# A graph network on one core: the batch aggregate of the first pair sweep goes through PSUM, and VectorE makes three of thirteen copies

### What does this kernel compute?

```python
D = jnp.abs(x[:, :, None, :] - x[:, None, :, :])
h = jnp.einsum('bijc,oc->bijo', D, W1) + b1
m = jnp.mean(h, axis=(0, 1, 2))
v = jnp.mean((h - m) ** 2, axis=(0, 1, 2))
h = (h - m) / jnp.sqrt(v + EPS) * g1 + be1
h = _leaky(h)
s = jnp.einsum('bijo,uo->biju', h, W2)[..., 0] + b2[0]
s = jnp.where(A_init > 0, s, NEG)
A = jax.nn.softmax(s, axis=-1)
y = jnp.einsum('bij,bjc->bic', A, x)
...
```

### What does the change do?

AGG moves from SBUF to PSUM, into the bank that holds XB, behind XB's 256 columns. The aggregation and the one-column copy ahead of it write there, and the copy to BAG reads there. VectorE makes the large copies of steps 1, 6 and 11 in place of 1 and 9; ScalarE makes ten instead of eleven.

```diff
-COPY_ON_DVE = (1, 9)
+COPY_ON_DVE = (1, 6, 11)
...
-        AGG = PT[:, 0, 4 * B:4 * B + 3]
...
         XB = PS[1][:, 0:N]
+        AGG = PS[1][:, N:N + 3]
```

### Where does the old version spend its time?

How to read it: one execution, slowest core, us unless ns; L and a number is a source line. 1 busy time by engine, 2 the same in 40 slices (tenths; PEclk the granted TensorE clock), 3 DMA queues, 4 the chain that set the end, 5 groups by cost and what they waited for, 6 DMA issues and landing times.

```text
span 2757.0 us, 51765 instructions
## 1 busy us (share of the span) xinstructions
PE 2127.2 (77%) x15816; PEld 961.7 (35%) x15816; DVE 2484.9 (90%) x3824; ACT 2282.8 (83%) x2613; POOL 1515.3 (55%) x1194
## 2 busy tenths in 40 slices
PE   3777777667777777777777777768999898999577
PEld 3666665212211122221122211123444444444366
DVE  5999998699999999999999999988889998999566
ACT  2777776779999999999999999977888888888366
POOL 4566665879889889888888988911111110110000
PEclk8999998889999999999999999989999999999689
DMA  3000000334444444443444444478899999998301
GB/s 98 26 29 29 29 27 13 161 137 168 169 167 175 166 164 170 163 174 160 174 168 165 175 163 167 167 280 319 314 326 325 329 330 321 328 325 296 130 23 38
DMA packets 156320, 488.28 MB, mean 177 GB/s; under 512 B 18528, under 2 KB 44192, under 8 KB 155872
## 3 DMA queue, kind: packets, MB, share of 16 engines
q1 hardware_dynamic: 148976, 474.02, 45.7%
q0 software_dynamic: 4688, 12.83, 1.3%
q10 hardware_dynamic: 2592, 0.66, 0.1%
HBM read 252.32 MB, written 235.13 MB: 177 GB/s over the span
## 4 chain that ended last, share of the span: by engine, by line
ACT 29%; issue 23%; PE 18%; DVE 18%; DMA 8%; ACTq 1%; POOL 1%; DVEq 1%
ACT ARENA L730 13%; ACT YG L741 7%; PE PSUM L1063 5%; PE PSUM L1006 5%; DVE SM L1379 4%; DMA STATS<-skew 4%; ACT YG L730 4%; DMA skew<-HT 4%; DVE ARENA L1228 3%; PE PSUM L1022 3%; ACT ARENA L753 2%; DVE YG L1287 2%; PE PSUM L1128 1%; DVE mx L1242 1%; ACT YG L769 1%
## 5 line engine op out<-in xcount | busy, mean ns | idle before, releaser
L583 POOL TENSOR_TENSOR ARENA<-HT 128x2048 f32<-128x2048 f32 x256 | 921.7, 3628 | 84.0 <-PE PSUM L1022 83.9
L1022 PE MATMUL PSUM<-ARENA,W1T 128*64 128x512 f32 x3072 | 750.0, 620 | 267.9 <-ACT YG L741 260.2
L730 ACT ACTIVATE ARENA<-ARENA 128x2048 f32<-128x2048 f32 x384 | 729.7, 1934 | 69.3 <-DVE ARENA L1366 62.9
L1379 DVE BATCH_NORM_STATS2 SM<-PSUM 128x6 f32<-128x512 f32 x1024 | 648.5, 684 | 53.2 <-PE PSUM L1022 47.5
L1022 PEld LDWEIGHTS PSUM<-ARENA,W1T 128*64 128x64 f32 x3072 | 194.2, 138 | 805.3 <-issue 677.5
L741 ACT ACTIVATE YG<-PSUM 128x1024 f32<-128x1024 f32 x352 | 365.5, 1038 | 1.9 <-DVE SM L1379 1.7
L1022 PE MATMUL PSUM<-YG,W1T 128*64 128x512 f32 x1024 | 250.7, 616 | 62.5 <-ACT YG L741 62.5
L1366 DVE TENSOR_TENSOR ARENA<-HT,PSUM 128x2048 f32<-128x2048 f32 x128 | 290.9, 2272 | 0.0
L583 POOL TENSOR_TENSOR YG<-HT 128x2048 f32<-128x2048 f32 x64 | 231.7, 3620 | 62.4 <-PE PSUM L1022 60.5
L605 POOL DMA_DIRECT2D skew<-HT x32 | 17.9, 559 | 428.7 <-ACT HT L801 428.7
L730 ACT ACTIVATE YG<-YG 128x2048 f32<-128x2048 f32 x128 | 245.0, 1922 | 0.0
(11 more groups left out here) (257 smaller groups left out, 4089.4 us busy)
## 6 DMA issues: line engine op xcount, KB each, us to landing
kept<-YG SPq DMA_DIRECT2D x416, 512.0 KB, 2.6
MN<-kept SPq DMA_DIRECT2D x224, 512.0 KB, 5.8
ARENA<-kept SPq DMA_DIRECT2D x192, 512.0 KB, 6.0
ARENA<-in_adj_dram SPq DMA_DIRECT2D x32, 256.0 KB, 2.7
STATS<-skew POOLq DMA_DIRECT2D x32, 256.0 KB, 6.5
resid<-YG SPq DMA_DIRECT2D x32, 128.0 KB, 1.7
masks<-MN SPq DMA_DIRECT2D x1, 4096.0 KB, 11.2
H<-masks SPq DMA_DIRECT2D x32, 128.0 KB, 4.9
```

Of the source, the lines that this page charges most:

```text
L583: pool.tensor_tensor(pairs(PD[k % RING]), ahead(b, k), here(b, k), ALU.subtract).then_inc(diff_pool, 1)
L730: act.activation(PD[k % RING], PD[k % RING], ACT.Abs).then_inc(abs_a, 1)
L1022: ins = pe.matmul(lane(phase, k)[half * MID:(half + 1) * MID, c * 512:(c + 1) * 512], W1T[:, :], split[:, 2 * c:2 * c + 2, half, :], start ...
L1379: ins = dve.bn_stats(BNS[:, k * 12 + i * 6:k * 12 + i * 6 + 6], lane(phase, k)[:, i * 512:(i + 1) * 512])
```

### How fast was the old version?

| | before |
|---|---|
| time, median of 3 runs | 2758.29 us (2753.2 to 2763.97) |
| the profiled execution | 2758.79 us, span 2757.0 us |
| TensorE matmul busy | 2127.2 us (77%) |
| VectorE busy | 2484.9 us (90%) |
| ScalarE busy | 2282.8 us (83%) |
| GpSimd busy | 1515.3 us (55%) |

### What happened to the run time?

| | before | after |
|---|---|---|
| time, median | 2757.54 us (2753.2 to 2763.97, 4 runs) | 2658.19 us (2652.99 to 2662.23, 4 runs) |
| the profiled execution | 2758.79 us, span 2757.0 us | 2652.99 us, span 2651.2 us |
| VectorE busy | 2484.9 us (90%) | 2424.0 us (91%) |
| ScalarE busy | 2282.8 us (83%) | 2246.6 us (85%) |
| GpSimd busy | 1515.3 us (55%) | 1509.6 us (57%) |

What follows compares the result with a forecast made beforehand. ScalarE and VectorE, both nearly full in the first pair sweep, were taken as the bound; 2.0 us times 31 batches is 62, plus perhaps 8 for the first held copy: 2758 - 70 = 2688 us, range 2668 to 2714.

Steps and rivals of the forecast that it cites:

- the direction: Whole kernel: faster by over 0.5% with chance 0.94, within 0.5% with 0.04, slower with 0.02.
- The reading of the small copy: First pair sweep: the SBUF-to-SBUF copy, median 2.75 us, is held until GpSimd lets go; from PSUM about 0.2 us.
- The part of the third large copy: Per batch, VectorE gains one large copy at a pitch of 1.12 us; ScalarE loses one of about 0.9 to 1.0.
- the sum: Whole kernel: 62 us from 31 batches plus perhaps 8 from the first copy, 2758 - 70 = 2688 us.
- 40.9 us: First pair sweep before the change: length of a batch, from small copies starting between 551.5 and 1820.0 us.
- 38.4 us of ScalarE's work: First pair sweep after the change: ScalarE's work per batch, with one large copy fewer.
- 2.0 us saved: First pair sweep: gain per batch, from about 40.9 to about 38.9 us; times 31 it is 62 us.
- Some 0.5 us of waits left: First pair sweep after the change: waits per batch between two balanced engines, giving a batch of about 38.9 us.
- Perhaps 8 more: First batch: extra gain of perhaps 8 us from the first small copy, which was held for 16.2 us.

### Why the direction was right and the size too small

**The main cause.** A VectorE copy of two values per partition, from SBUF to SBUF, was held in each of the 31 batches in which GpSimd was still subtracting: a median of 2.75 us, 16.20 us in the first. In all 31 it ended 0.02 to 0.03 us after a GpSimd subtraction did. ScalarE then stood idle until VectorE had made its next subtraction (1.60 us a batch, 14.98 us in the first). With the aggregate in PSUM the copy takes 0.15 us. This alone, with the large copies left where they were, brought the kernel to 2687.85 us, ratio 0.9738; the whole change gives 2658.19 us, ratio 0.9637. So about 70 of the 99 us come from the end of the hold and 30 from the third large copy. That the hold is the cause is shown: with the aggregate left in SBUF, the large copies at steps 1, 6 and 11, and the small copy split into two of one column (0.14 us each), the ratio is 0.9636. The clock that TensorE was granted does not explain it: before, it was 0.96 of full speed (2.4 GHz) in some stretches of 200 us between 600 and 1600 us and 0.99 in others, and a batch took 40.6 us in all of them; after, it was 1.00.

**The reading of the small copy was right in what mattered.** From one end (copy at 1217.75, GpSimd at 1217.73) and the spread from 0.17 to 16.2 us the prediction inferred that GpSimd held the copy, and that a copy out of PSUM would take about 0.2 us: 0.15 measured. It was too wide in saying that a copy from SBUF to SBUF is held: the one-column copy ahead of the aggregation took 0.15 us at 546.79, in a GpSimd run (539.01 to 549.81), in the trace of before already. The Trainium skill, SBUF: State Buffer, Who interferes with whom, says that a VectorE copy in a two-port mode and a GpSimd operation exclude each other. The Trainium skill, VectorE: DVE Perf Modes, What auto-detection actually checks, asks of the two-port mode that float32 can take a single source and a destination in SBUF, with outermost dimensions other than one that are both even or equal. I read this to mean that one column per partition, which has no such dimension, can't take the mode. The runs agree: two columns from SBUF are held (2.75 us), one column (0.14 us) or a PSUM source (0.15 us) is not. That the port mode is the reason is not shown: no run reads the mode itself.

**The part of the third large copy was right in sign.** Moving one more large copy to VectorE takes 0.9 us of ScalarE's work from each batch: 2687.85 us without it, 2658.19 with it. Alone, with the hold left, the new places of the large copies brought 24 us (ratio 0.9918): VectorE was then the limit, busy 196.86 us of 200. It had one more large copy to make, a shorter hold (median 2.10 us in place of 2.75), and 11.0 us of waits for TensorE in 1000 us in place of 31.5; what each of these was worth no run separates.

**The step that failed is the sum.** The prediction put a batch at 40.9 us before, and after at 38.4 us of ScalarE's work and 0.5 of waits, 38.9: 2.0 us saved. Measured in the steady state, a batch takes 40.6 us before (from the small copy at 1215.00 to the next) and 37.9 after (from that at 1230.75 to the next), 2.7 saved:

```profile
1255.62 2.75 DVE L1396 COPY PT<-PT 128x2 f32 x1
```

```profile
1268.66 0.15 DVE L1396 COPY PT<-PSUM 128x2 f32 x1
```

- "38.4 of work" for ScalarE was too much. It came from ScalarE's busy share times the batch. By starts, an absolute value takes 1.80 us (1225.95 to 1227.75) and a copy 0.91 (1225.04 to 1225.95): 16 x 1.80 + 10 x 0.91 = 37.9.
- "Some 0.5 us of waits left" was an allowance without a row. Hardly any was left: ScalarE is busy for 200.00 of 200 us after, and the batch is the 37.9 us of its pitches.
- "40.9 us" before was too much: the mean from 551.5 to 1820.0 holds the first, held batch. That error of 0.3 us went the other way.
- "Perhaps 8 more" for the first hold was too little. With the 2.0 us of every batch the prediction gave the first one 10 us. It took 54.0 us before and 37.9 after: 16 us, about as long as the hold itself, since ScalarE idled 14.98 us of it.

Together: the 30 batches behind the first gained 80 us where the forecast had 60, and the first 16 where it had 10. That is 26 of the 29 us between the forecast gain of 70 and the 99 us measured. The prediction put nothing on what follows the last of these 31 steps from batch to batch; there the end of the sweep became 2.7 us shorter (47.2 to 44.5 us). The range, 20 us to the fast side, allowed for less than this.

### What carries over to other kernels?

Look for tiny operations whose longest duration is many times their shortest, and see what ends when they end: a copy of two numbers per partition here held a nearly full engine (192.31 us of 200) for 2.75 us a batch, and one-column copies, or a source in PSUM, avoided it. For the work of a full engine add up the pitches from start to start, not busy shares, and charge for waits only where a row shows who would still wait. Once the hold was off, moving work from the limiting engine to the freed one paid a further 30 us; with the hold left, the same move paid 24.

### What did the runs show of the hardware that was not expected?

- How long the two-column copy is held depends on what GpSimd has lined up. In the steady state it ended with the subtraction under way, even where the next one followed at once: with the copy two steps earlier it ended at 1208.95, one subtraction at 1208.92, and the next had begun at 1208.88. In the first batch of before it was held from 551.53 to 567.73 us, over the subtraction under way and four more, in a run that GpSimd made without a wait. The Trainium skill, SBUF: State Buffer, Who interferes with whom, speaks of a hold for the whole instruction; the first batch shows several. Which subtractions go ahead was not settled by a run.
- A longer ScalarE record need not be a slower operation: the absolute value has a mean of 1.93 us before and 2.58 us after (L730 in ARENA over the whole span), while its pitch stays 1.80 us. Having no idle time is not enough for this: with the aggregate in PSUM and the large copies left in place ScalarE was busy for 200.00 of 200 us too, and between 600 and 1600 us the mean was 1.99 us there and 2.62 with the whole change. What lengthens the records stays open.
- Splitting one copy into two made it cheaper: 2 x 0.14 us in place of a median of 2.10 us, with the same large copies, and 76.6 us off the kernel.
